# Counting edges with one-hots: where the value of an edge goes, and in which type destinations are compared

## What was changed

The factor (1 or 256) leaves the key one-hot and goes into the source one-hot of the same edge. On VectorE the key one-hot becomes one comparison, and the source one-hot a comparison and a product. On ScalarE the Relu of two tiles at once becomes one Relu per tile, Relu(v - v (r - s)^2), with v and -v read per partition. Two operations make -v and a bf16 copy of the relative destinations once per pass. The window one-hot compares two bf16 tensors, a prepared pattern `win_each` and the copy, and its layout is window place by tile instead of tile by window place; TensorE reads it with a stride.

```diff
+        key_minus = dst_sb[:, :].bitcast(F32)
+        rel_b = sb("rel_b", [P, TILES], BF16)
+        win_each = sb("win_each", [P, WIN, TPC], BF16)
...
         win_onehot = left[:, 0:TPC * WIN].bitcast(BF16).rearrange(
-            "p (s t w) -> p s t w", s=2, t=TPC)
+            "p (s w t) -> p s w t", s=2, t=TPC)
...
+                dve.tensor_copy(win_each[:, :, :], win_i[:, :].unsqueeze(2).to_broadcast([P, WIN, TPC]))
...
             dve.tensor_scalar(key_value[:, :], odd_f[:, :], 255.0, 1.0, ALU.mult, ALU.add)
+            dve.tensor_scalar(key_minus[:, :], odd_f[:, :], -255.0, -1.0, ALU.mult, ALU.add)
+            dve.tensor_copy(rel_b[:, :], rel[:, :])
...
-                        dve.tensor_scalar(key_onehot[:, k % 2, t, 0:KEYS], key_iota[:, 0:KEYS], key[:, at], key_value[:, at],
-                                          ALU.is_equal, ALU.mult)
+                        dve.tensor_scalar(key_onehot[:, k % 2, t, 0:KEYS], key_iota[:, 0:KEYS], key[:, at], None, ALU.is_equal)
                         if t < SRC_ON_DVE:
-                            dve.tensor_scalar(src_onehot[:, k % 2, t, :], key_iota[:, 0:P], src_place[:, at], None, ALU.is_equal)
+                            dve.tensor_scalar(src_onehot[:, k % 2, t, :], key_iota[:, 0:P], src_place[:, at], key_value[:, at],
+                                              ALU.is_equal, ALU.mult)
                     dve.tensor_tensor(
-                        win_onehot[:, k % 2, :, :],
-                        rel[:, bass.ds(c * TPC, TPC)].unsqueeze(2).to_broadcast([P, TPC, WIN]),
-                        win_iota[:, :].unsqueeze(1).to_broadcast([P, TPC, WIN]),
+                        win_onehot[:, k % 2, :, :], win_each[:, :, :],
+                        rel_b[:, bass.ds(c * TPC, TPC)].unsqueeze(1).to_broadcast([P, WIN, TPC]),
                         ALU.is_equal).then_inc(keys_ready, 1)
...
-                            last = pe.matmul(degs[k % 2][:, 0:WIN], ones_b[:, :], win_onehot[:, k % 2, t, :],
+                            last = pe.matmul(degs[k % 2][:, 0:WIN], ones_b[:, :], win_onehot[:, k % 2, :, t],
...
-                    act.activation(src_onehot[:, k % 2, SRC_ON_DVE:, :], squares[:, k % 2, SRC_ON_DVE:, :], ACT.Relu,
-                                   bias=1.0, scale=-1.0).then_inc(onehot_ready, 1)
+                    for t in range(SRC_ON_DVE, TPC):
+                        at = bass.ds(c * TPC + t, 1)
+                        ins = act.activation(src_onehot[:, k % 2, t, :], squares[:, k % 2, t, :], ACT.Relu,
+                                             bias=key_value[:, at], scale=key_minus[:, at])
+                    ins.then_inc(onehot_ready, 1)
```

## The computation

```python
def gcn_layer(x, W, b, src, dst, num_nodes):
    h = x @ W
    deg = jnp.zeros((num_nodes,), dtype=h.dtype).at[dst].add(1.0) + 1.0
    dinv = jax.lax.rsqrt(deg)
    coef = dinv[src] * dinv[dst]
    msg = h[src] * coef[:, None]
    agg = jnp.zeros_like(h).at[dst].add(msg)
    agg = agg + h * (dinv * dinv)[:, None]
    return agg + b
...
h = jnp.maximum(_layernorm(x), 0.0)
x = x + gcn(gcn(gcn(h)))            # relu after the first two
h = jnp.maximum(_layernorm(x), 0.0)
for _ in range(3):                  # message steps
    m = _mlp(jnp.concatenate([h[src], h[dst], edge_attr], axis=-1), ...)
    agg = jax.ops.segment_sum(m, dst, num_segments=n)
    upd = _mlp(jnp.concatenate([h, agg], axis=-1), ...)
    h = _layernorm(h + upd, ln_g, ln_b)
x = x + h
```

## The kernel as it stood

| | |
|---|---|
| median of 3 runs | 2334.12 us |
| profiled execution | 2328.86 us, span 2327.2 us |
| counting stage, from the first key one-hot to the last | 50.7 to 296.4 us of the span |
| VectorE / ScalarE / TensorE / GpSimd busy in 60 to 180 us | 119.58 / 82.93 / 74.47 / 41.14 us |
| granted TensorE clock in 60 to 180 us | 0.87 |
| VectorE, ScalarE, TensorE, GpSimd busy over the whole span | 50%, 31%, 80%, 60% |

### Profiler output for the unedited kernel

One profiled execution on the slowest core, in us unless ns is written; L12 is line 12 of the kernel. 1 busy time (PEld: TensorE's weight loads), 2 busy tenths in 40 slices (PEclk: granted clock), 3 DMA queues, 4 the chain that ended last, 5 costly groups with the idle time before them and its releaser, 6 DMA issues. The chain is left out here.

```text
span 2327.2 us, 45208 instructions
## 1 busy us (share of the span) xinstructions
PE 1864.8 (80%) x11073; PEld 1408.3 (61%) x11073; DVE 1171.6 (50%) x3551; ACT 731.6 (31%) x1391; POOL 1399.0 (60%) x1436
## 2 busy tenths in 40 slices
PE   3665679999958888888886898888885888888986
PEld 3333334444436777666664676767773677777765
DVE  7999976535243444444442344444443344444443
ACT  6667644434341222222221122222221111111111
POOL 1333334433037777777755777777774777777774
PEclk8889889999968888888885878898787777777777
DMA  2000034442034555555534545545552444555442
GB/s 61 0 0 0 0 82 110 118 119 66 1 113 125 125 133 130 128 132 127 126 88 112 127 124 131 135 127 126 129 133 78 123 119 124 127 127 128 123 125 69
DMA packets 231861, 236.79 MB, mean 102 GB/s; under 512 B 77378, under 2 KB 198668, under 8 KB 231796
## 3 DMA queue, kind: packets, MB, share of 16 engines
q1 hardware_dynamic: 191860, 154.12, 24.9%
q0 software_dynamic: 39936, 81.87, 15.4%
HBM read 201.32 MB, written 34.51 MB: 101 GB/s over the span
## 5 line engine op out<-in xcount | busy, mean ns | idle before, releaser
L1690 POOL DMA_INDIRECT shared<-src_table,idx x1248 | 1187.0, 951 | 442.7 <-issue 379.9
L1739 ACT ACTIVATE shared<-bank,b_col 128x512 f32<-128x512 f32 x312 | 214.3, 687 | 877.1 <-PE bank L1834 873.9
L1834 PE MATMUL bank<-ident,shared 128*128 128x128 f32 x1248 | 286.8, 324 | 202.9 <-DMA shared<-src_table,idx 201.5
L1843 PE MATMUL bank<-w,shared 128*128 128x128 f32 x2496 | 429.8, 328 | 2.6 <-ACT shared L1739 2.6
L1853 PEld LDWEIGHTS bank<-shared 128*128 128x128 f32 x2496 | 396.6, 241 | 30.3 <-issue 17.6
L1853 PE MATMUL bank<-shared 128*128 128x39 f32 x2496 | 390.0, 317 | 20.8 <-DVE shared L1543 13.7
L1834 PEld LDWEIGHTS bank<-ident,shared 128*128 128x128 f32 x1248 | 192.0, 162 | 351.9 <-DMA shared<-src_table,idx 275.9
L1843 PEld LDWEIGHTS bank<-w,shared 128*128 128x128 f32 x2496 | 391.6, 239 | 3.4 <-issue 3.4
L1543 DVE TENSOR_TENSOR shared<-bank,b_neg 128x512 f32<-128x512 f32 x312 | 215.2, 690 | 236.0 <-PE bank L1843 234.2
L1827 PE MATMUL bank<-shared,w1c_pair 96*128 96x512 bf16 x624 | 223.8, 445 | 39.1 <-DMA shared<-edge_table 39.1
L1507 DVE COPY idx<-src_sb 128x4 int32 (+1 forms) x312 | 60.7, 195 | 370.4 <-PE bank L1834 356.8
(11 more groups left out here) (216 smaller groups left out, 1988.8 us busy)
## 6 DMA issues: line engine op xcount, KB each, us to landing
shared<-edge_table SPq DMA_DIRECT2D x312, 192.0 KB
shared<-dst_short SPq DMA_DIRECT2D x312, 117.0 KB
shared<-src_table,idx POOLq DMA_INDIRECT x1248
edge_table<-x_nm SPq DMA_DIRECT2D x104, 128.0 KB, 2.4
shared<-dst_table SPq DMA_DIRECT2D x312, 29.2 KB
x_nm<-in_edge_q SPq DMA_DIRECT2D x13, 512.0 KB, 3.6
edge_table<-x_nm SPq DMA_DIRECT2D x104, 64.0 KB, 1.8
dst_table<-shared SPq DMA_DIRECT2D x47, 96.0 KB
```

What stands on the lines that cost most here:

```text
L1690: pool.indirect_dma_start(out=rows[:, j, :], out_offset=None, in_=src_old, in_offset=bass.IndirectOffsetOnAxis(ap=idx[:, j:j + 1].bitcast( ...
L1739: act.activation(r1[:, k % 2, :], z[k % 2][:, :], ACT.Relu, bias=b1_col[:, 0:1]).then_inc(relu1_done, 1)
L1834: ins = pe.matmul(z[k % 2][:, t * P:(t + 1) * P], rows[:, k * TPC + t, :], ident[:, :], start=False, stop=(t == TPC - 1), is_transpose=True)
L1843: ins = pe.matmul(y[k % 2][:, t * P:(t + 1) * P], r1[:, k % 2, t * P:(t + 1) * P], w2[:, :], start=True, stop=True)
```

## On the chip

New time over old: 0.9943, so faster.

The kernel after takes 2318.74 us (median of 5 runs, 2316.09 to 2320.95) against 2334.12 us before; the ratio is 0.9943, 95% interval 0.9925 to 0.9961, which is 9.1 to 17.5 us less. The predicted time was 2316 us.

A forecast was written before the change was run, and what follows sets the result against it. The prediction took VectorE to bound the counting stage: -112 and -83 ns make -195 ns per chunk, times 104 chunks -20 us, plus about 1 us preparing, -19 us; forecast 2316 us, range 2305 to 2327.

The forecast's parts named there:

- VectorE sets the stage's pace: Counting stage: VectorE, busy 119.58 of 120 us, sets the pace, so every nanosecond off its loop should shorten the stage.
- A per-partition operand costs about 56 ns on VectorE: VectorE's one-hots: four key one-hots lose one operand (-224 ns), two source one-hots gain one (+112 ns), -112 ns per chunk.
- The all-bf16 comparison takes half the time per element and saves 83 ns: Destination one-hot on VectorE, 306 ns for 156 elements: all-bf16 operands, if they halve the per-element time, save 83 ns.
- Key and source one-hots also lose time now and then; I leave that as it is: VectorE's one-hots sometimes exceed their usual length (key mean 483, median 415 ns); the forecast left this unchanged.
- Without the faster comparison it is -11 us: Counting stage: if all-bf16 operands bring no gain, that term is zero and the total saving is 11 us.
- ScalarE keeps about 0.2 us per chunk: Counting stage: two Relus add some 0.3 us per chunk, leaving ScalarE about 0.2 us of its 0.70 us waits.
- the forecast's way to the slower side: ScalarE's two Relus take over 0.8 us more, its chain bounds near 2.5 us per chunk, kernel 2347 us; slower: chance 0.04.
- About 1 us for the added preparing operations: Three added preparing operations were forecast to cost about 1 us in total, against the 20 us saved.

## Afterwards

### Why the prediction was right in its time, and what it missed

The time before was 2334.12 us, 2316 us was forecast with a range of 2305 to 2327, and 2318.74 us was measured. In the profiled executions the counting stage, 104 chunks, went from 245.7 to 235.0 us. The cause of the gain is shorter work on VectorE, which is busy nearly without a gap in this stage: a chunk's instructions there are 195 ns shorter by their medians, and 103 ns of that reach the end. About 92 ns are missing. Of these, 82 ns are a larger loss, by which is meant what the mean of a one-hot stands above its median, summed over the four key and two source one-hots that VectorE makes for a chunk: VectorE stands longer while GpSimd adds the counts of a chunk.

That the whole time came within 3 us of the forecast is in part luck. The forecast took 20 us off the stage, which gave 10.7. The medians are 15.4 us apart, and the profiled pair shows no cause for the other 4.7 us. Two slips in the forecast's arithmetic change little: 297 less 50.7 is 246.3 us and not 246.6 for the stage, and a sum of -19 us gives 2315 us and not 2316.

- **VectorE sets the stage's pace: right.** It stayed busy for 119.07 of the 120 us from 60 to 180 us, as it was before (119.58).
- **A per-partition operand costs about 56 ns on VectorE: right, it is 60 to 62 ns.** The key one-hot lost one and went from 415 to 355 ns; the source one-hot gained one and went from 241 to 303 ns. With the GpSimd add cut from 275 words to 22 in both kernels, VectorE took 1.67 us from a chunk's first key one-hot to its window one-hot by the old code and 1.55 by the new, 0.11 us less before rounding, as was forecast for the factor's move.
- **The all-bf16 comparison takes half the time per element and saves 83 ns: right in the size.** The window one-hot, the comparison of destinations, went from 306 to 227 ns. Its types and its layout changed together, and no run tells their shares or measures the time per element. Alone in the kernel before, the new comparison made the stage 5.2 us shorter in one trace, where 79 ns x 104 would be 8.2, and the whole kernel 11.4 us (7.0 to 14.9).
- **"Key and source one-hots also lose time now and then; I leave that as it is": this is the step that failed.** The sum took the loss as a constant, and it is not one. It went from 360 to 442 ns per chunk: 4 key one-hots stand 68 then 47 ns above their median, 2 source one-hots 44 then 127 ns. It belongs to GpSimd's add of 275 words: when GpSimd adds only 22 words in the kernel after, 8 ns are left, and in the kernel before 4 ns. The Trainium skill, page "SBUF — State Buffer", section "Who interferes with whom", says that VectorE in a 2-port mode and GpSimd exclude each other for a whole instruction. The traces agree: a key one-hot that starts 0.04 us after the start of an add takes 0.80 us in place of 0.355, and it ends 0.16 us after the add does. No view names the mode that an instruction runs in. The window one-hot never stretched (at most 314 ns before, 239 after).
- **"Without the faster comparison it is -11 us": near for the stage.** The factor's move alone made the stage 9.7 us shorter (loss 404 ns) and the whole kernel 8.4 us. The parts do not add in the stage: 9.7 and 5.2 us alone, 10.7 together, by one trace each.
- **ScalarE keeps about 0.2 us per chunk: right that it does not bind, wrong in the size.** Each of the two Relus takes 488 ns, and they replaced one of 417. ScalarE waited 10.2 us for TensorE over all 104 copies, 0.1 us each, in place of 0.7. So its work per chunk grew by 0.5 us, from 1.67 to 2.17, and not by the 0.3 that was forecast. The Trainium skill, page "ScalarE: Activation LUTs", section "What ACT_TABLE_LOAD costs", puts a per-partition operand at about 93 ns; the trace agrees, since the square over as many elements with one such operand takes 389 ns and the Relu with two 488. With one Relu for both tiles again (factor left out there) ScalarE got its waits back, 53.5 us in 210, yet the loss stayed at 436 ns and the stage took 233.2 us: by one trace each, the second Relu costs 1.8 us. So the forecast's way to the slower side did not come near.
- **"About 1 us for the added preparing operations": not seen.** The first key one-hot starts at 50.7 us before and after.

Why the loss grew can be read from the traces. Each add lengthens one one-hot (97 of 97 adds before and after), by the time from that one-hot's start to the end of the add less a value near 0.23 us. Before, the add took 0.82 us and the one-hot came 0.22 us after its start; after, 0.80 and 0.13. That gives 0.36 and 0.44 us per chunk, the whole of the growth. What comes between the two starts is mostly the window one-hot and the addition of the degrees, which never stretch and now take less: from the window one-hot to the next key one-hot it is 0.28 us in place of 0.35. So work saved beside the add turns into waiting behind it. It does not come through ScalarE: with one Relu for both tiles the adds gathered again near the window one-hot (73 of 97 within 0.35 us, against 44 with two Relus and 72 before), and the one-hot still came 0.14 us after the add's start.

This is read from the traces and not isolated by a run. The run meant to show it, the new comparison alone, missed: the loss fell to 250 ns, since VectorE stood idle ahead of the next key one-hot. Nor does a run show that the full 195 ns would come through without the larger loss, since with the short add another bound takes over. The interval of the whole-kernel gain, 9.1 to 17.5 us, holds both the medians' 15.4 and the stage's 10.7.

### What to carry to other kernels

Count per-partition operands when an instruction is short: here one more costs VectorE some 60 ns and ScalarE nearly 100, so put a factor on the operand that is made less often. A mean well above the median of one instruction can be another engine's time inside it, as the add's was here. It is not a constant: look in the timeline for what runs beside the other engine's instruction, and when the change shortens just that, forecast a range from all of the saving to none of this part. Before taking such a wait away, look for the bound behind it.

### What the runs showed that I had not expected

- Behind the wait for GpSimd stands a second bound, VectorE's own issue. With the add cut to 22 words the loss of 0.36 us per chunk was gone from the kernel before, but the stage fell by only 9.6 us (245.7 to 236.1) where 0.36 x 104 would be 37; for the kernel after it fell by 9.3 us (235.0 to 225.7). VectorE then idles around the addition of the degrees, ahead of which its sequencer loads a register in 0.30 us per chunk, and for 0.45 us once in each loop pass of four chunks (10.9 us in 24 waits, "issue"). In the new code with the short add the addition starts 0.50 us after the load's end in nearly every chunk (standard deviation 0.01), while with the full add the load ended 1.1 us before it. That the load holds the addition back is inferred from this; no run took it away.
- The comparison alone lowered the loss from 360 to 250 ns, and most of it came back as idle time ahead of the next key one-hot (0.12 to 0.24 us from the addition to it): a wait that vanishes at the add reappeared at issue.
- The granted TensorE clock in the stretch 60 to 180 us differed between near-equal kernels, 0.87 before, 0.91 after and 1.00 with the factor's move alone. TensorE waited for VectorE in all of them, so this did not move the bound. Whether it moved the moment of the copy, and so of the add, no run shows, since none changed the clock alone.
